# A decoder block with experts: the second projection joined to attention, and the router's threshold searched two bits a round

**Profiler page.** The page is one execution under the profiler, slowest core; times in us unless marked ns, Lnnn a source line. Parts: engine busy times, 40 slices in busy tenths (PEclk is TensorE's granted clock), DMA queues, the critical chain, the costliest instruction groups (busy, mean ns, idle before and its releaser), DMA issues. The chain is left out here.

```text
span 1803.2 us, 42958 instructions
## 1 busy us (share of the span) xinstructions
PE 1692.5 (94%) x16862; PEld 951.5 (53%) x16862; DVE 1495.3 (83%) x1964; ACT 1215.3 (67%) x2304; POOL 245.8 (14%) x306
## 2 busy tenths in 40 slices
PE   7999999999999999999999999999999771599997
PEld 4645555555555555555555555555554670267886
DVE  5579999999999999999999999999995458645652
ACT  2327888888888888888888888888888330022231
POOL 0332013000000000000000000000000001235553
PEclk9999999999999999999999999999999885599999
DMA  7560442222233222223322222332200440025342
GB/s 253 189 180 28 101 97 39 38 41 38 52 64 52 38 40 40 38 52 63 51 41 39 41 37 52 61 53 41 39 14 14 145 164 0 24 74 137 83 128 24
DMA packets 93652, 121.95 MB, mean 68 GB/s; under 512 B 24060, under 2 KB 70716, under 8 KB 90348
## 3 DMA queue, kind: packets, MB, share of 16 engines
q1 hardware_dynamic: 84492, 109.22, 26.9%
q0 software_dynamic: 6144, 8.39, 2.7%
q10 hardware_dynamic: 2816, 1.61, 0.3%
HBM read 79.35 MB, written 38.54 MB: 65 GB/s over the span
## 5 line engine op out<-in xcount | busy, mean ns | idle before, releaser
L227 DVE TENSOR_REDUCE pmax<-ps 128x2 f32<-128x1024 f32 x1024 | 1192.6, 1216 | 53.2 <-PE ps L220 46.3
L869 ACT ACTIVATE pt<-ps 128x512 f32<-128x512 f32 x2048 | 1077.7, 599 | 181.4 <-PE ps L569 170.3
L220 PE MATMUL ps<-kp,qp 48*128 48x512 f32 x2048 | 626.5, 464 | 2.4 <-DVE pmax L227 2.4
L923 PE MATMUL ps<-pt,v_st 128*32 128x256 f32 (+1 forms) x10752 | 589.7, 335 | 0.2 <-ACT pt L869 0.2
L569 PE MATMUL ps<-qp,kp 50*128 50x512 f32 x2048 | 562.5, 422 | 0.5 <-ACT pt L869 0.5
L569 PEld LDWEIGHTS ps<-qp,kp 50*128 50x128 f32 x2048 | 294.4, 185 | 258.7 <-ACT pt L869 250.9
L923 PEld LDWEIGHTS ps<-pt,v_st 128*32 128x32 f32 x10752 | 265.7, 109 | 265.3 <-issue 192.3
L220 PEld LDWEIGHTS ps<-kp,qp 48*128 48x128 f32 x2048 | 246.1, 184 | 115.0 <-issue 90.0
L1452 ACT ACTIVATE ao<-ps,b_col 128x512 f32<-128x512 f32 x64 | 44.0, 688 | 156.5 <-PE ps L1591 156.5
L210 POOL CAST m_parts<-rowmax_t 128x32 fp32r<-128x32 f32 x64 | 13.4, 210 | 839.7 <-DVE rowmax_t L239 839.7
L1605 PE MATMUL ps<-v_all,ao 128*128 128x256 f32 x512 | 112.5, 381 | 0.8 <-ACT ao L1452 0.8
(11 more groups left out here) (196 smaller groups left out, 944.0 us busy)
## 6 DMA issues: line engine op xcount, KB each, us to landing
kp<-k_parts SPq DMA_DIRECT2D x186, 128.0 KB, 4.5
v_all<-L_ffn_w SPq DMA_DIRECT2D x16, 1024.0 KB, 8.4
qp<-q_parts SPq DMA_DIRECT2D x186, 64.0 KB, 4.0
q_parts<-pt SPq DMA_DIRECT2D x16, 512.0 KB, 2.7
k_parts<-pt SPq DMA_DIRECT2D x16, 512.0 KB, 3.0
o_rows<-o_sb SPq DMA_DIRECT2D x64, 128.0 KB, 2.0
sums_c<-o_rows SPq DMA_DIRECT2D x512, 0.5 KB
m_rows<-m_parts SPq DMA_DIRECT2D x256, 2.0 KB
```

Of the source, the lines that this page charges most:

```text
L220: last = nc.tensor.matmul(slot[:, half * CH:(half + 1) * CH], qp[rows, r, a * P:(a + 1) * P], kp[rows, r, c * CH:(c + 1) * CH], start=True ...
L227: v.reduce_max(pmax[:, u % 2, 2 * k:2 * k + 2], slot.rearrange("p (f t) -> p f t", f=2), AX.X).then_inc(groups_out, 1)
L869: nc.scalar.activation(pt[:, s % PTS, half * CH:(half + 1) * CH], bank(n % SCORE_BANKS), ACT.Exp, scale=SCALE).then_inc(scores_out, 1)
L923: last = mm(acc[32 * j:32 * (j + 1), first * QB:(first + many) * QB], v_st[:, h % NBUF, kt, :], probs[:, :, j * QB:(j + 1) * QB], start=kt ...
```

**Timings so far.**

| what | us |
|---|---|
| time, median of 3 runs (1805.63 to 1806.42) | 1806.25 |
| the profiled execution's own time | 1805.18 |
| its span | 1803.2 |
| last matmul of attention ends | 1405.64 |
| first matmul of the projection block (L1114) starts | 1412.48 |
| first chunk's normalised rows are complete (L1067) | 1424.78 |
| last logits written (L1074) ends | 1480.47 |
| first operation of the router block (ScalarE's table load, L1245) starts | 1486.43 |
| masks after the search (L1294) start | 1533.40 |
| a warm chunk's projection (L1114, 16 matmuls, at 1441.33) | 3.62 |

**Computes.**

```python
h = _layernorm(x) * (1 + ca) + sa
x = x + ga * attn(h, ...)              # 16 heads of 16, softmax, out @ W_o + b_o
h = _layernorm(x) * (1 + cb) + sb
scores = softmax(h @ router_w + router_b)        # (4096, 8)
G, idx = jax.lax.top_k(scores.T, 512)            # each expert picks its rows
h1 = relu(einsum('ekh,ehf->ekf', h[idx], w1) + b1)
eo = einsum('ekf,efh->ekh', h1, w2) + b2
y = zeros_like(h).at[idx].add(eo * G[..., None])
x = x + gb * y
```

**Modification.** The block of the projection goes. Its work is appended to the engines' streams in attention's block, and the projection of the first chunk stands ahead of attention's last scores. On VectorE a chunk's residual and statistics come before the chunk ahead of it is normalised. The turning back of the rows and their store move into the router's block, beside the search. The first two experts' weights are loaded during attention's last units.

The search takes two bits a round, 8 rounds on the upper bits and 7 on the lower ones, as floats of integers. Each round tests three limits: two are counted on VectorE, the third on ScalarE as a sum of signs, and matmuls add them up. VectorE's and TensorE's loops are unrolled.

```diff
-BITS = 7
+DIGITS = (8, 7)
+LOW_BITS = 2 * DIGITS[1]
-TOPBIT = 29
+ROUNDS = sum(DIGITS)
...
+        def post_act(act, take_last_output):
+            def take_h2(n):
+                act.wait_ge(h2_turned, n + 1)
+                for k in range(KD):
+                    nc.scalar.activation(h2_of(n)[:, k, :], turned_bank(k), ACT.Identity,
+                                         bias=mod_col[:, 2, k, b_of(n)], scale=mod_col[:, 3, k, b_of(n)]).then_inc(h2t_ready, 1)
+            def root(n):
+                at = slice(n % 2 * CT, (n % 2 + 1) * CT)
+                act.wait_ge(var2_done, n + 1)
+                nc.scalar.activation(nwt[:, 1, at], nwt[:, 0, at], ACT.Sqrt).then_inc(root2_done, 1)
+            root(0)
+            take_last_output()
+            act.wait_ge(late_out, 1)
+            for n in range(chunks):
+                if n + 1 < chunks:
+                    root(n + 1)
+                take_h2(n)
+        def post_dve(dve, link, invert_first, invert_last):
+            v = nc.vector
+            def residual(n):
+                par = n % 2
+                for half in range(2):
+                    dve.wait_ge(y_full, n * 2 + half + 1)
+                    rows = xb[:, n * CT + half * 2:n * CT + half * 2 + 2, :]
+                    v.tensor_tensor(rows, y_bank(half).rearrange("p (t d) -> p t d", d=D), rows, ALU.add).then_inc(y_out, 1)
+                dve.wait_ge(y_out, n * 2 + 2)
+                for t in range(CT):
+                    last = v.bn_stats(stats[:, par, t, :], xb[:, n * CT + t, :])
+                link(last)
+                for t in range(CT):
+                    last = v.bn_aggr(mv[:, par * CT + t, :], stats[:, par, t, :])
+                link(last)
+                at = slice(par * CT, (par + 1) * CT)
+                v.tensor_scalar_add(nwt[:, 0, at], mv[:, at, 1], EPS).then_inc(var2_done, 1)
+            def normalise_rows(n):
+                par = n % 2
+                at = slice(par * CT, (par + 1) * CT)
+                dve.wait_ge(root2_done, n + 1)
+                newton(v, link, rstd2[:, par, :], nwt[:, 0, at], nwt[:, 1, at], nwt[:, 2, at])
+                if n > 1:
+                    dve.wait_ge(h2_turned, n - 1)
+                for t in range(CT):
+                    last = v.tensor_scalar(xn2[:, par, t, :], xb[:, n * CT + t, :], mv[:, par * CT + t, 0:1],
+                                           rstd2[:, par, t:t + 1], ALU.subtract, ALU.mult)
+                last.then_inc(xn2_ready, 1)
+            def take_logits(n):
+                dve.wait_ge(l_full, n + 1)
+                v.tensor_tensor(logits[:, n * CT:(n + 1) * CT, :],
+                                logits_bank(n)[:, 0:CT * E].rearrange("p (t e) -> p t e", e=E),
+                                rb_row[:].unsqueeze(1).broadcast_to([P, CT, E]), ALU.add).then_inc(l_out, 1)
+            dve.wait_ge(xb_ready, 2 * NB)
+            dve.wait_ge(late_in, 16 * 6)
+            residual(0)
+            invert_first()
+            for n in range(chunks):
+                if n + 1 == 3:
+                    invert_last()
+                if n + 1 < chunks:
+                    residual(n + 1)
+                normalise_rows(n)
+                if n > 0:
+                    take_logits(n - 1)
+            take_logits(chunks - 1)
+        def project_rows(pe, n):
+            if n == 0:
+                pe.wait_ge(xb_ready, 2 * NB)
+                pe.wait_ge(groups_out, STEPS)
+                pe.wait_ge(normalised, G // HG // NB * HALVES)
+            if n >= NCH and n % 2 == 0:
+                pe.wait_ge(normalised, (G // HG - 1) * HALVES + (n - NCH) // 2 + 1)
+            for half in range(2):
+                if n > 0:
+                    pe.wait_ge(y_out, n * 2 + half - 1)
+                for t in range(2):
+                    at = (n % NCH) * CH + (half * 2 + t) * P
+                    for k in range(KD):
+                        last = nc.tensor.matmul(y_bank(half)[:, t * D:(t + 1) * D], ao[:, n // NCH * KD + k, at:at + P],
+                                                wog[:, n // NCH, k, :], start=k == 0, stop=k == KD - 1)
+                last.then_inc(y_full, 1)
+        def post_pe(pe):
+            def turn_h2(n):
+                pe.wait_ge(xn2_ready, n + 1)
+                if n > 0:
+                    pe.wait_ge(h2t_ready, n * 2)
+                for k in range(KD):
+                    for t in range(CT):
+                        last = nc.tensor.transpose(turned_bank(k)[:, t * P:(t + 1) * P], xn2[:, n % 2, t, k * P:(k + 1) * P], ident[:])
+                last.then_inc(h2_turned, 1)
+            def route(n):
+                pe.wait_ge(h2t_ready, n * 2 + 2)
+                if n == 1:
+                    pe.wait_ge(acc_out, UNITS)
+                if n > 1:
+                    pe.wait_ge(l_out, n - 1)
+                for t in range(CT):
+                    for k in range(KD):
+                        last = nc.tensor.matmul(logits_bank(n)[:, t * E:(t + 1) * E], h2_of(n)[:, k, t * P:(t + 1) * P],
+                                                rw_sb[:, k, :], start=k == 0, stop=k == KD - 1)
+                last.then_inc(l_full, 1)
+            project_rows(pe, 1)
+            for n in range(chunks):
+                turn_h2(n)
+                if n + 2 < chunks:
+                    project_rows(pe, n + 2)
+                route(n)
...
+                    if u == UNITS - 2:
+                        sp.wait_ge(v_staged, G)
+                        for e in range(2):
+                            sp.dma_start(w1_sb[e], w1_v[e]).then_inc(weights_in[e], 16)
+                            sp.dma_start(w2_sb[e], w2_v[e]).then_inc(weights_in[e], 16)
...
-                take_output(UNITS - 1)
+                post_act(act, lambda: take_output(UNITS - 1))
...
-                invert(UNITS - 2)
+                def invert_last():
+                    dve.wait_ge(sums_in[1], G * 128)
+                    inverse(v, 1).then_inc(inverse_made, 1)
+                post_dve(dve, links["dve"], lambda: invert(UNITS - 2), invert_last)
 
...
+                    if block == blocks - DELAY:
+                        project_rows(pe, 0)
                 for block in range(blocks - DELAY, blocks):
                     weigh(block)
...
+                post_pe(pe)
...
+            high, low, bits_high, bits_low = (pt[:, 4, i * 2 * P:(i + 1) * 2 * P] for i in range(4))
+            bits_high, bits_low = bits_high.bitcast(I32), bits_low.bitcast(I32)
...
+                    for n in range(chunks):
+                        sp.wait_ge(h2_ready, n * 2 + 2)
+                        sp.dma_start(h2_rows[:, n * CT:(n + 1) * CT, :], h2_c[:, n % 2]).then_inc(h2_stored[n % 2], 16)
...
+                    def take_rows(g):
+                        n, half = divmod(g, 2)
+                        act.wait_ge(rows_turned, g + 1)
+                        if n > 1 and half == 0:
+                            act.wait_ge(h2_stored[n % 2], n // 2 * 16)
+                        nc.scalar.copy(h2_c[:, n % 2, half * 2:half * 2 + 2, :],
+                                       bank(6 + half).rearrange("p (t d) -> p t d", d=D)).then_inc(h2_ready, 1)
+                    for r in range(ROUNDS):
+                        phase = r // DIGITS[0]
+                        act.wait_ge(data_set, phase + 1)
+                        act.wait_ge(limits_set, r + 1)
+                        with nc.allow_low_precision(reason="a sum of 256 signs is exact"):
+                            nc.scalar.activation(signs[:], (high, low)[phase], ACT.Sign, bias=limits[:, 2:3], scale=-1.0,
+                                                 accum_out=sign_sum[:]).then_inc(signed, 1)
+                        if r == 0:
+                            act.wait_ge(low_cut, 1)
+                            nc.scalar.copy(low, bits_low).then_inc(low_made, 1)
+                        take_rows(r)
+                    take_rows(ROUNDS)
...
-                    v.memset(cand[:], 1 << TOPBIT)
-                    link(v.memset(bit[:], float(1 << TOPBIT)))
+                    def start_digits(phase):
+                        step, half_step = 4.0 ** (DIGITS[phase] - 1), 0.5
+                        if phase == 0:
+                            step, half_step = step * (1 << LOW_BITS), half_step * (1 << LOW_BITS)
+                        for j in range(3):
+                            v.memset(steps_of[:, j:j + 1], (j + 1) * step)
+                            v.memset(limits[:, j:j + 1], (j + 1) * step - half_step)
+                        link(v.memset(base[:], -half_step))
+                        dve.sem_inc(limits_set, 1)
+                    start_digits(0)
                     dve.wait_ge(turned_s, 1)
-                    link(v.tensor_copy(by_row[:], bank(0)[:, 0:2 * P].rearrange("p (a b) -> p a b", a=2)))
-                    def probe(rounds, last=False):
```

(235 more changed lines are left out.)

**After the run.** The edit cost 0.53% of the run time.

The changed kernel takes 1814.78 us (median of 5 runs, 1814.49 to 1816.17) against 1806.25 us, a ratio of 1.0053 (95% interval 1.0038 to 1.0068): it is slower by 0.53%. Its profiled span is 1812.3 us, 9.1 us longer than before.

| stretch | before, us | changed, us | difference |
|---|---|---|---|
| start to the first chunk's normalised rows | 1424.78 | 1419.31 | -5.47 |
| first to last chunk's normalised rows | 46.64 | 75.32 | +28.68 |
| last normalised rows to the router's block | 15.01 | 12.14 | -2.87 |
| router's block to the first count | 6.04 | 6.63 | +0.59 |
| first count to the masks | 40.93 | 29.55 | -11.38 |

The account below looks back on a forecast made before the run. The prediction took a loop of VectorE and TensorE, with a clock falling in its pauses, to bound the projection stage. The stage's 8 us later end and the search's saving of about 8 us cancel: 1806 us, range 1796 to 1815.

Parts of the forecast that it names:

- the search: Router's search: 15 rounds are 31 us, plus 1.5 us for the low half; against 41 us it saves about 8 us.
- That loop: Projection stage: VectorE takes the next residual before normalising, TensorE projects only behind the turning; a chunk takes 9.8 us, not about 7.
- The loop's length: Projection stage: 4.5 us from turning to second half's add, another 5.6 to normalising's end, of which 0.4 goes; 9.8 us.
- The clock: Projection stage: TensorE idles over 3 us a pass and its clock falls to 0.50; a pass taken as 11.6 us.
- the strongest way to the faster side: Projection stage: clock holds through short pauses, a pass costs 9.8 us, stage breaks even; 1797 us, chance of faster 0.32.
- The sum of the stage: Projection stage: at 11.6 us a pass over six passes, the stage ends 8 us later than before.
- the first normalised rows: Start of the projection stage: first rows projected inside attention and a barrier gone; expected 7 us sooner.
- the six passes: Projection stage: six passes from chunk to chunk, each taken as 11.6 us.
- the pace before: Projection stage of the kernel before: a chunk taken as about 7 us.
- the tail: End of the projection stage: turning rows for storage moves into the search; expected 5 us shorter.
- A round of two bits: Router's search: one count of 0.48 us in the open, a second on VectorE, other work hidden; 2.05 us a round.

**Why the prediction was wrong.**

The prediction was no change, 1806 us in a range of 1796 to 1815 with a chance of 0.36, and 0.32 for slower. The kernel took 1814.8 us, 8.5 us or 0.53% more: slower, just inside the range. That it stayed inside is luck in part: the search saved 3.4 us more than forecast, and without that the same stage would have given 1818 us.

**The main cause, named but not given its weight.** In the changed order VectorE takes the next chunk's residual before it normalises this one, and TensorE projects the chunk after next only behind the turning of this one, so each waits for the other once a chunk. That loop was seen ahead of the run. It is the cause of the slower outcome: with VectorE's two calls exchanged and nothing else, the kernel took 1773.1 us, 41 us less (by the ratios), its steady passes 5.9 us instead of 12.2.

**The loop's length was right.** It was put at 9.8 us a chunk from the durations of a warm chunk. With TensorE kept busy in the pauses and its clock at 1.00, a pass took 9.68 us, and the kernel 1801.1 us. Its parts fit too: from the turning to the second half's residual 4.6 us (4.5 were forecast), from there to the end of the normalising 5.0 us (5.2).

**The clock was right in kind and a little too small.** A pass was put at 11.6 us for a clock that would fall in the pauses; five passes took 11.94 us in the mean, and the sixth 13.24 us for another reason (below). In the trace the clock reads 0.50 in most of the turning and the first part of the projection after each pause, and the projection takes 4.2 to 5.6 us instead of 3.6. The Trainium skill, page "TensorE: Matmul & The Clock Gate", section "HAM oscillation — how this bites in real kernels", describes this pattern: a loop that waits in every iteration (there for a DMA) pays for the fall of the clock in every iteration, and it advises to restructure the loop. The trace agrees, with 0.50 behind the pauses, and so does the run with the better order, whose clock stayed at 1.00 to the last projection.

**What the prediction called the strongest way to the faster side** was a clock that holds through the pauses, so that the stage breaks even and the search's gain shows, 1797 us. The clock did not hold; where it was made to, the stage still ended 6.0 us later than before, and the kernel came to 1801.1 us.

**The sum of the stage was the step that failed.** It had the projection stage end 8 us later, so that the search's 8 us would cancel it; it ended 20.3 us later. As it is worded, the sum does not come out: six passes of 11.6 us instead of 7, less 7 us at the start and 5 at the tail, are 15.6 us, which would have made the forecast slower. About 8 come out only if six passes of 11.6 us replace seven chunks of 7 us. Read so, it missed by parts: the first normalised rows came 5.5 us sooner, not 7 (1.5 us; a 128x4 product on VectorE took 2.19 us instead of 0.16, beside a multiplication on GpSimd); the six passes were 0.56 us longer than forecast in the mean (3.3 us, of which 2.1 are one addition on VectorE that took 2.27 us instead of 0.17, again beside GpSimd, a term that the forecast did not have); the last chunk's own normalising, which VectorE does 2.4 us behind the one before it, was left out (2.4 us); the pace before was taken as 7 us a chunk and is 6.66 us, over seven chunks (2.4 us); the tail became 2.9 us shorter, not 5 (2.1 us; TensorE runs in it at a clock of 0.50, and its two sets of logits take 3.58 us each instead of 1.85); the rest, 0.6 us, is rounding. All five misses point the same way.

**The search was put too low.** A round of two bits was put at 2.05 us and took 1.88 us, and from the first count to the masks the search took 29.6 us and not 32.5; it saved 11.4 us and not 8. The new search put alone into the kernel before gave 1793.9 us against 1805.0. So the two parts did not cancel: the joined projection cost 21 us and the search gave 11.

**What to carry to other kernels.**

When work is joined across engines that each run in a fixed order, follow one chunk around through all engines' orders and add up the ring, the closed loop of waits: here two orders that are each reasonable made a ring of 9.7 us where a pass can take 5.9 us, and exchanging two calls on either side broke it (from 1814.8 us to 1795.1 us on TensorE, to 1773.1 us on VectorE). Look at what fills each gap before an exchange: on TensorE it opened a wait of 1.54 us for ScalarE in each pass. And price a ring with the clock its own pauses leave (here 2.3 us a pass), not with the clock of the busy stage it replaces.

**What the runs showed of the hardware that was not expected.**

A GpSimd operation can hold a tiny VectorE operation for nearly its whole length. In the changed kernel, GpSimd and VectorE at 1415 and 1440:

```profile
1414.94 2.34 POOL L894 TENSOR_TENSOR ao<-ao,stage_a 128x1024 f32<-128x1024 f32 x1 [37.59 <-DMA stage_a<-inverse_sums]
...
1415.10 2.19 DVE L167 TENSOR_TENSOR nwt<-rstd 128x4 f32<-128x4 f32 x1
...
1439.91 2.34 POOL L894 TENSOR_TENSOR ao<-ao,stage_a 128x1024 f32<-128x1024 f32 x1 [22.63 <-DMA stage_a<-inverse_sums]
1440.00 2.27 DVE L778 TENSOR_SCALAR nwt<-mv 128x4 f32<-128x4 f32 x1
```

The second VectorE operation adds a constant to 128x4 elements. It takes 2.27 us where it takes 0.17 us in the other passes, and it ends as GpSimd's multiplication ends. The product of 128x4 at 1415.10 takes 2.19 instead of 0.16 us and ends with GpSimd too. The addition lies on the ring, and its pass is the longest, 13.24 us; the product stands ahead of the first normalised rows, which came 1.5 us later than forecast. The Trainium skill, page "SBUF — State Buffer", section "SBUF: two separate sides", has GpSimd and VectorE share a pair of ports as an exclusive lock, which the first to start takes for its whole instruction; it concerns VectorE operations in a mode with two ports or, against a GpSimd operation that reads SBUF, with two inputs in SBUF. The product with two SBUF inputs agrees with it in its number; whether the addition ran in such a mode no run here shows.
